# The work between attention and the group stage, spread over the last attention batches, and the halves of the normed x kept batch by batch

**Trace summary.** How to read it: one execution, slowest core, us unless ns; L and a number is a source line. 1 busy time by engine, 2 the same in 40 slices (tenths; PEclk the granted TensorE clock), 3 DMA queues, 4 the chain that set the end, 5 groups by cost and what they waited for, 6 DMA issues and landing times.

```text
span 1491.6 us, 27057 instructions
## 1 busy us (share of the span) xinstructions
PE 1312.0 (88%) x11442; PEld 615.8 (41%) x11442; DVE 1000.6 (67%) x1654; ACT 609.7 (41%) x1076; POOL 225.2 (15%) x170
## 2 busy tenths in 40 slices
PE   4799999999999999935859999997989999998788
PEld 3343434434344443322324554454434455454343
DVE  7766677676767777467866688877545777546642
ACT  5255555555556564445413333332234232332220
POOL 5576445454400000000000000000000000000000
PEclk9699999999999999967878999998999999998889
DMA  7868655565522200000213433333123343332101
GB/s 261 319 244 316 249 203 202 202 220 200 199 104 89 118 2 1 2 28 29 70 44 110 111 121 93 108 113 112 63 81 121 100 121 117 97 124 90 60 15 43
DMA packets 52632, 182.62 MB, mean 122 GB/s; under 512 B 6496, under 2 KB 6880, under 8 KB 50464
## 3 DMA queue, kind: packets, MB, share of 16 engines
q1 hardware_dynamic: 50928, 178.58, 34.7%
q0 software_dynamic: 576, 2.10, 0.4%
q10 hardware_dynamic: 1008, 0.23, 0.1%
HBM read 148.37 MB, written 32.51 MB: 121 GB/s over the span
## 4 chain that ended last, share of the span: by engine, by line
PE 66%; DVE 23%; ACT 4%; DMA 3%; issue 3%; SPq 1%; DVEq 0%; ACTq 0%
PE ps L752 14%; PE ps L593 13%; PE ps L533 6%; PE ps L580 6%; PE ps L564 6%; PE ps L676 4%; PE ps L791 3%; PE ps L882 3%; DVE arena L1505 3%; DVE arena L1502 3%; DMA arena<-norm_rows 2%; DVE arena L1310 2%; PE ps L946 1%; DVE arena L1340 1%; PE ps L659 1%
## 5 line engine op out<-in xcount | busy, mean ns | idle before, releaser
L1340 DVE TENSOR_REDUCE arena<-ps 128x1 f32<-128x802 f32 x256 | 248.4, 989 | 146.0 <-PE ps L564 144.5
L1051 ACT ACTIVATE arena<-ps 128x512 f32<-128x512 f32 (+1 forms) x416 | 228.7, 596 | 162.3 <-PE ps L580 160.2
L752 PE MATMUL ps<-arena,wh 128*128 128x512 f16 x1024 | 255.1, 406 | 10.5 <-ACT arena L1137 10.5
L752 PEld LDWEIGHTS ps<-arena,wh 128*128 128x128 f16 x1024 | 104.0, 104 | 144.8 <-issue 31.8
L580 PE MATMUL ps<-arena 104*128 104x512 f16 (+1 forms) x416 | 156.7, 388 | 0.3 <-ACT arena L1051 0.3
L593 PE MATMUL ps<-arena 128*32 128x256 f32 (+1 forms) x1664 | 134.2, 394 | 3.9 <-DVE arena L1359 3.9
L564 PE MATMUL ps<-arena 96*128 96x401 f16 x512 | 133.6, 345 | 4.6 <-issue 2.9
L593 PE MATMUL ps<-arena,ones 128*32 128x256 f32 (+1 forms) x1664 | 129.3, 383 | 0.0
L752 PE MATMUL ps<-arena,wl 128*128 128x512 f16 x512 | 121.0, 379 | 0.0
L465 POOL TENSOR_TENSOR wl<-wst,wh 128x1024 f16<-128x1024 f32 x50 | 107.4, 2148 | 4.2
L533 PE MATMUL ps<-arena 128*64 128x400 f32 (+1 forms) x512 | 103.5, 551 | 1.9 <-DVE arena L1322 1.6
(11 more groups left out here) (233 smaller groups left out, 1665.7 us busy)
## 6 DMA issues: line engine op xcount, KB each, us to landing
arena<-in_ctx SPq DMA_DIRECT2D x16, 3202.0 KB, 11.8
wst<-in_w SPq DMA_DIRECT2D x52, 512.0 KB, 7.4
wh<-w SPq DMA_DIRECT2D x46, 512.0 KB, 3.6
wl<-w SPq DMA_DIRECT2D x46, 512.0 KB, 4.5
arena<-norm_rows SPq DMA_DIRECT2D x64, 256.0 KB, 4.9
w<-wh SPq DMA_DIRECT2D x48, 256.0 KB, 4.2
w<-wl SPq DMA_DIRECT2D x48, 256.0 KB, 5.2
norm_rows<-arena SPq DMA_DIRECT2D x16, 256.0 KB, 2.0
```

What stands on the lines that cost most here:

```text
L752: last = mm(bank(j), a[:, c, j % 2, :], b[:, c, :], start=(k == 0), stop=(k == 3 * VC - 1))
L1051: f(pr[k % 2][0:nk, 512 * q:512 * q + 512], ps[0:nk, n % 2, :], ACT.Exp, scale=SC).then_inc(s_exp, 1)
L1340: V.tensor_reduce(mxp[:, n // 2, n % 2:n % 2 + 1], ps[:, o:o + 2, 0:KB], AX.XY, ALU.max).then_inc(s_itemfree, 1)
```

**Timings so far.**

| what | value |
|---|---|
| time, median of 3 runs | 1498.29 us |
| the profiled execution's own time | 1493.38 us |
| its span in the trace | 1491.6 us |
| TensorE (PE) busy | 1312.0 us (88%) |
| VectorE (DVE) busy | 1000.6 us (67%) |
| ScalarE (ACT) busy | 609.7 us (41%) |
| GpSimd (POOL) busy | 225.2 us (15%) |
| the chain that ended last, by engine | PE 66%, DVE 23%, ACT 4%, DMA 3% |

**Task.**

```python
xn = layernorm(x)                                   # x: 16 x 64 x 512, eps 1e-5
q = heads(xn @ w_q); k, v = split(ctx @ w_kv)       # 16 heads of 32; ctx: 16 x 1601 x 512, one k and v for all heads
x = x + concat(softmax(q k^T / sqrt(32)) v) @ w_concat

proj = layernorm(x) @ W_in^T                        # gate 1024, value 1024, params 64
value = silu(dw_bias + conv4(value_raw))            # depthwise over time, 4 taps
dt = clip(softplus(params[...,0] + dt_bias), 1e-4, 0.1); kd = 0.5 sigmoid(params[...,1]); A = exp(A_log)
bc = value @ W_bc^T, as 32 heads x 4 rows of 32, each row divided by (its norm + 1e-8)   # Bz, Bx, Cz, Cx
for t in 64 steps:                                  # per head and state n
    S = 1 / (1 + dt kd + dt^2 A)
    z = S (z - dt A s + dt Bz u); s = s + dt z + dt Bx u; y = Cz.z + Cx.s
x = x + ((y + skip value) silu(gate)) @ W_out^T

xf = layernorm(x); d = distance of xf to 32 prototypes; w = softmax(-d / max(|temp|, 0.1))
x = x + sum over the two nearest n of w_n/(w_1+w_2) * (A[n] (B[n] xf) + bias[n])         # rank 16
```

**Change tried.** Six of the eight concat products, the layer norm of half 0, its parameters and the coefficients of the recurrence's units 0 and 1 are issued inside batches 10 to 15 of attention, at the tiles that the new tables name; 28 steps of the recurrence run in batch 15. The values of half 0 follow right behind attention, with the last two concat products between them and four PSUM banks instead of two. The layer norm of half 1 is split and stands after the values and inside group 0, its parameters in groups 0 to 2. `xbh` and `xbl` are now written in plain order (batch by batch), and the products that read them as moving operand (`wide`, `params`) take their columns in time order, 64 elements apart. The buffers in the arena are placed anew.

```diff
-KV_AT, Q_AT, V_AT, TURN_AT = (0, 5), 9, 12, 10
+Q_AT, V_AT, TURN_AT = 9, 12, 10
 XG = ((0, 2), (2, 4), (4, 8))
 QG = [(0, 1, 0, 4), (1, 1, 0, 4), (2, 2, 0, 2), (2, 2, 2, 2)] + [(t0, 2, m, 1) for t0 in (4, 6) for m in range(4)]
 PVB, SIDE = 2, 3
 QBANK = (2, 4)
-CONST_AT = (11, 10)
+CONST_AT = (5, 10)
+CAT_AT = ((10, 4), (10, 10), (11, 4), (12, 4), (15, 3), (15, 5))
+CATBANK = (SIDE, SIDE, SIDE, SIDE, SIDE, 4, SIDE, PVB)
+LN_AT = ((11, 10), (12, 10), (13, 4), (13, 10))
+PARAM_AT, DT_AT, DAMP_AT = (14, 0), (14, 6), (14, 7)
+PART_AT = {2: (0, 1), 3: (2, 3), 4: (4, 5), 5: (6, 7), 6: (8,), 8: (9,), 9: (10, 11)}
+SPREAD_AT = {(14, 10): (0,), (14, 11): (1, 2), (14, 12): (3,), (15, 9): (4, 5), (15, 10): (6, 7)}
+SPREADBANK = (SIDE, 4, 5, 6)
+SCALE_AT = (15, 10)
+STEPS_AT = (0, 2, 2, 2, 2, 2, 2, 2, 2, 3, 3, 3, 3)
+REST = 18
...
-        def by_batch(a):
-
-            return a.rearrange("p c (t b) -> p c b t", b=HB)
+        LN = {2: (xn_b, (6, 7)), 3: (xn_b, (4, 5)), 4: (xn_c, (4, 5)), 5: (xn_c, (0, 1)), 6: (xn_b, (6, 7))}
+
+        def by_time_order(a):
+
+            return a.rearrange("p (b t) -> p t b", b=HB)
 
...
+            def cat(t):
+
+                if t == 0:
+                    weights_there(pe, 1)
+                if t < 4:
+                    side_free(pe, ("cat", t))
+                elif t == 4:
+                    pe.wait_ge(s_bcc, 4)
+                elif t == 6:
+                    pe.wait_ge(s_x1, 5)
+                pe.wait_ge(s_oh, 2 * t + 2)
+                pe.wait_ge(s_ol, 2 * t + 2)
+                w_hi, w_lo = (w[:, 1, :].rearrange("p (c n) -> p c n", c=DC) for w in (wh, wl))
+                k = 0
+                for a, b in ((oth, w_hi), (oth, w_lo), (otl, w_hi)):
+                    for c in range(DC):
+                        last = mm(bank(CATBANK[t]), a[:, c, t * P:(t + 1) * P], b[:, c, :], start=(k == 0), stop=(k == 3 * DC - 1))
+                        k += 1
+                last.then_inc(s_y, 1)
+
+            def ln_turn(i):
+
+                pe.wait_ge(ln_sems[2][2], i + 1)
+                side_free(pe, ("ln", i))
+                for c in range(DC):
+                    last = nc.tensor.transpose(bank(SIDE)[:, c * P:(c + 1) * P], xn_b[:, i % 2, c * P:(c + 1) * P], ident[:, :])
+                last.then_inc(ln_sems[2][3], 1)
+
+            def wide(half, n, v, dst, done):
+
+                s = chunk_at(half, n + v // 4)
+                if v % 4 == 0:
+                    weights_there(pe, s)
+                hi = wh[:, slot(s), :].rearrange("p (c n) -> p c n", c=DC)
+                lo = wl[:, slot(s), :].rearrange("p (c n) -> p c n", c=DC)
+                cols = slice((v % 4) * P, (v % 4 + 1) * P)
+                k = 0
+                for a, b in ((hi, xbh), (hi, xbl), (lo, xbh)):
+                    for c in range(DC):
+                        last = mm(dst.rearrange("p (t b) -> p t b", b=HB), a[:, c, cols], by_time_order(b[:, c, :]), start=(k == 0), stop=(k == 3 * DC - 1))
+                        k += 1
+                last.then_inc(done, 1)
+
+            def value_early(v):
+
+                if v == 0:
+                    pe.wait_ge(ln_sems[2][4], 4)
+                    pe.wait_ge(ln_sems[2][5], 4)
+                    pe.wait_ge(s_bcc, 8)
+                    pe.wait_ge(s_x1, 6)
+                wait(pe, s_cv, v - 3)
+                wide(0, 0, v, bank(4 + v % 4), s_vp)
+
+            def params(hf):
+
+                pe.wait_ge(ln_sems[2 + hf][4], 4)
+                pe.wait_ge(ln_sems[2 + hf][5], 4)
+                pe.wait_ge(s_cact, 2)
+                pe.wait_ge(s_cdve, 3)
+                if hf == 0:
+                    side_free(pe, ("param",))
+                xh, xl = ((xbh, xbl), (early_h, early_l))[hf]
+                k = 0
+                for a, b in ((wph, xh), (wph, xl), (wpl, xh)):
+                    for c in range(DC):
+                        last = mm(ps[64 * hf:64 * hf + 64, (SIDE, 5)[hf], :].rearrange("p (t b) -> p t b", b=HB), a[:, c, :], by_time_order(b[:, c, :]),
+                                  start=(k == 0), stop=(k == 3 * DC - 1))
+                        k += 1
+                last.then_inc(s_pp, 1)
+
+            def dt_turn(hf):
+
+                pe.wait_ge(s_dt0, hf + 1)
+                if hf == 0:
+                    side_free(pe, ("dt",))
+                own = slice(32 * hf, 32 * hf + 32)
+                for b in range(HB):
+                    bp, e = divmod(b, 2)
+                    last = mm(ps[T * e:T * e + T, (SIDE, 7)[hf], 32 * bp:32 * bp + 32], one_batch(cp[hf][own, 1, :], b),
+                              ident[own, own], start=True, stop=True)
+                last.then_inc(s_dt, 1)
+
+            def spread(u, m):
+
+                if u > 0:
+                    wait(pe, s_bcc, 4 * u + m - 1)
+                elif m == 0:
+                    pe.wait_ge(s_pdr, 1)
+                    pe.wait_ge(s_dtc, 1)
+                elif m < 3:
+                    pe.wait_ge(s_itemfree, ITEMS * B - 1)
+                else:
+                    pe.wait_ge(s_itemfree, ITEMS * B)
+                if u == 1 and m == 0:
+                    pe.wait_ge(s_bcc, 4)
+                gp, j = divmod(m, 2)
+                hf, p, th = u // SUB, u // 2 % NPASS, u % 2
+                for k in range(2):
+                    c0 = (PG * p + 2 * gp + k) * P
+                    last = mm(ps[:, 6 + m % 2 if u else SPREADBANK[m], HC * k:HC * (k + 1)], (sel_1, sel_a)[j][0:96, c0:c0 + P],
+                              pd[0:96, hf, j, HC * th:HC * (th + 1)], start=True, stop=True)
+                last.then_inc(s_bc, 1)
 
...
+                    if (b, kt) in CAT_AT:
+                        cat(CAT_AT.index((b, kt)))
+                    if (b, kt) in LN_AT:
+                        ln_turn(LN_AT.index((b, kt)))
+                    if (b, kt) == PARAM_AT:
+                        params(0)
+                    if (b, kt) == DT_AT:
+                        dt_turn(0)
+                    for use in SPREAD_AT.get((b, kt), ()):
+                        spread(use // 4, use % 4)
+
+
             for hf in range(2):
...
+                if hf == 0:
+                    for v in range(4):
+                        value_early(v)
+                    cat(6)
+                    cat(7)
+                    for v in range(4, VC):
+                        value_early(v)
+                    pe.wait_ge(s_cv, 6)
+                    layer_norm(3, range(2))
+                    pe.wait_ge(s_x1, 8)
...
+                    if hf == 0 and g == 0:
+                        bc(0, 0)
+                        bc(0, 1)
+                        bc(0, 2)
+                        layer_norm(3, range(2, 4))
+                        bc(0, 3)
+                        values(0)
+                        ss(0)
+                        params(1)
+                        continue
...
-                        f(by_batch(hi_t)[:, :, 2 * i:2 * i + 2, :], src.rearrange("p c (b t) -> p c b t", b=2), ACT.Copy,
+                        f(hi_t[:, :, i * P:(i + 1) * P], src, ACT.Copy,
                           scale=XS).then_inc(hi, 1)
...
+            def ln_normal(i):
+
+                dve.wait_ge(s_rstd, i + 1)
+                wait(dve, ln_sems[2][3], i - 1)
+                V.tensor_scalar(xn_b[:, i % 2, :], x[:, i, :], mv[:, i, 0:1], rstd[:, i:i + 1], ALU.subtract,
+                                ALU.mult).then_inc(ln_sems[2][2], 1)
+
+            def ln_lo(i):
+
+                dve.wait_ge(ln_sems[2][4], i + 1)
+                src = ps[:, SIDE, :].rearrange("p (c t) -> p c t", c=DC)
+                cols = slice(i * P, (i + 1) * P)
+                last = V.scalar_tensor_tensor(xbl[:, :, cols], src, XS, xbh[:, :, cols], ALU.mult, ALU.subtract)
+                last.then_inc(ln_sems[2][5], 1)
+
...
+            def params(hf, part):
+
+                own, low = slice(32 * hf, 32 * hf + 32), slice(32 - 32 * hf, 64 - 32 * hf)
+                y, dt, r, kd = (cp[hf][own, j, :] for j in range(4))
+                pr_ = prod[hf][own, :]
+                if part == 0:
+                    dve.wait_ge(s_pe1, 2 * hf + 2)
+                    link(V.tensor_scalar(y, y, 0.11, None, ALU.min))
+                    link(V.tensor_scalar(r, y, LOG1P[-1], None, ALU.mult))
+                if 1 <= part <= 4:
+                    for c in LOG1P[-2::-1][2 * part - 2:2 * part]:
+                        link(V.scalar_tensor_tensor(r, r, c, y, ALU.add, ALU.mult))
+                if part == 4:
+                    V.tensor_scalar(dt, r, 1e-4, 0.1, ALU.max, ALU.min).then_inc(s_dt0, 1)
+                if part == 5:
+                    dve.wait_ge(s_dt0, hf + 1)
+                    link(V.scalar_tensor_tensor(r, kd, 0.5, dt, ALU.mult, ALU.mult))
+                    V.memset(pr_[:, 0:HB], 1.0)
+                    if hf == 0:
+                        V.memset(growth, 1.0)
+                if part == 6:
+                    link(V.tensor_scalar(pr_[:, HB:HB + HT], r, 1.0, None, ALU.add))
```

(184 more changed lines are left out.)

378 lines of the change are left out of this document (186 added, 192 removed).

**Outcome.** The kernel now needs 15.6% more time.

The changed kernel took 1730.25 us (median of 4 runs, 1729.15 to 1733.37) against 1497.44 us before: a ratio of 1.1559, with a 95% interval of 1.1531 to 1.1587. The profiled execution's span is 1727.4 us, 235.8 us more than before.

What follows compares the result with a forecast made beforehand. The chip was taken to wait in a line around attention's end, with TensorE setting the pace later. Groups 41 us earlier, more for first vectors, less about 14 us, left some 43 us: 1455 us, range 1430 to 1540 us.

Steps and rivals of the forecast that it cites:

- counter-case: Value and gate products: columns 64 elements apart read at half rate, 32 tiles gain up to 89 us, near 1540 us; slower 0.42.
- a gain of 43 us: Whole kernel: groups begin 41 us earlier, first vectors gain more, parameters give back about 14 us; some 43 us remain.
- The terms behind attention: Between attention and groups: two concat tiles (5 us) and eight value tiles (22 us), paced by the convolution, need some 33 us.
- the recurrence steps done ahead: Last attention batch: 28 recurrence steps done there, so the first vectors gain more than the groups' 41 us; no size given.
- the second half's parameters in the first groups: Groups 0 and 1: the second half's parameters, now placed there, give back about 14 us of the gain.
- The term that failed: End of attention: about 28 us later than 620.25 us, plus 7 us of VectorE delay, so at 655 us.
- 28 us of TensorE's work: Attention batches: six concat tiles (about 16 us) and norm, half the parameters and coefficient spreads (12 us) delay attention's end.
- 7 us of stalls: Batch 14: VectorE delays the maxima, adding 7 us to the end of attention.

**Why the prediction was wrong.**

**The main cause.** The value, gate and parameter products of the changed kernel read their moving f16 columns 128 bytes apart, and TensorE then takes 862 ns for a product of 512 columns where it took 218 ns for adjacent ones. The changed kernel with that step alone taken out, everything else kept (its values and gates permuted), took 1488.47 us instead of 1730.25 us: the reading costs 241.8 us (239 us by the ratios to the kernel before, 1.1559 and 0.9961), more than the whole loss of 232.8 us. From the other side, the old order with the spaced reading alone took 1719.25 us, 15% above the kernel before.

**Where the forecast gave the reading no price.** Its sum let the spaced columns be read at full pace and came to 1455 us; a slower reading stood only in its counter-case. That choice is the step that failed first: the price left out measured 241.8 us. It rested on no row, for the profile before shows no f16 operand read so, and the only rows that bore on it, weight loads of 64 spaced f32 columns at 217 ns against 135 ns for adjacent ones, spoke against it.

**Where the forecast did price it, the size was off.** Its counter-case took half the pace, 89 us for 32 tiles, and a time near 1540 us. The count of tiles was right and so was the cause it named, but a tile went from 2.78 us to 10.34 us, almost four times as long: 7.56 us more on each of 32 tiles is 242 us. A ratio of two mean times of f32 weight loads (217 to 135 ns, taken as half the pace) had been carried over to moving f16 columns. Tried one pattern to a tile, the pace followed the number of different stretches of 16 bytes: four columns to a stretch took 227 ns a product, two took 432 to 450 ns, one 869 to 918 ns, and runs of eight adjacent columns, the runs as far apart as the single columns of the change, 225 ns. The low granted clock of these stretches is not the cause: products of the change follow 859 ns apart at 1.00 and 860 ns apart at 0.50.

The Trainium skill's page "Advanced Engine Details and Errata", section "SBUF Cachelines", says that SBUF works in lines of 16 bytes and that at least two hits on a line are needed to hide its latency. The tiles agree with the 16 bytes; they do not agree with two hits being enough for f16 columns, as two to a stretch took twice the time of adjacent ones (432 to 450 ns against 217 ns) and only four came close to it (227 ns).

**What the order does by itself.** The forecast was a gain of 43 us; without the spaced reading it gained about 6 us (ratio 0.9961, 0.9937 to 0.9986). The terms behind attention held. Groups begin 34.6 us after the end of attention, where 33 us were forecast. From there to the first group's vectors it is 43.8 us instead of 63.7 us, 19.9 us less; the forecast gave no number for the recurrence steps done ahead, but its sum needs 16 us. Of the 16.6 us by which the first vectors lead the kernel before, 13.7 us are gone by the third group's vectors, where 14 us were forecast for the second half's parameters in the first groups; that these parameters are what takes them was not tried by itself. The term that failed is the end of attention: 655 us was forecast, and it came at 698.29 us. The forecast added 28 us of TensorE's work and 7 us of stalls; batches 5 to 15 grew by 76.7 us. Attention so ended 43 us later than forecast, as much as the whole gain that was forecast. These places are read from one execution of that kernel, which took 1496.04 us.

- Batches 5 to 9 grew by about 22 us in that kernel from work that the forecast left out altogether: pieces of constants, moved there, stand on VectorE ahead of the unpacking of q, for which TensorE waits before it turns v (16.7 us in five batches, 4.6 us before). The rest shows as a lower granted clock, 0.92 instead of 0.97, at which the same products kept TensorE busy for 184.07 us instead of 174.03 us. Moving only the constants four batches later took the kernel from 1488.47 to 1474.92 us, and those batches back to 179.1 us from 201.6 us (at 0.98); batches 10 to 13, where the constants went, gave 8.6 us of it back.
- Batches 10 to 13 grew by 22.9 us, from 129.0 to 151.9 us: TensorE was busy for 143.78 us instead of 129.1 us, with the concat tiles and turns that were moved there, and idle for the other 8 us, 6.1 us of that waiting for maxima from VectorE.
- Batch 14 grew by 23.4 us, from 28.1 to 51.5 us, and TensorE's busy time only from 26.13 to 37.51 us, at a granted clock of 0.83 (0.94 before): its idle time grew from 2.0 to 14.0 us, 12.0 us of it in waits for maxima, coefficients and exponentials of VectorE and ScalarE, which also worked on the damping parameters there. The allowance of 7 us for it was too small. No run took these parameters out of the batch, so their share is read from the trace alone and is not shown by an experiment.
- Batch 15 grew by 8.4 us, from 21.6 to 30.0 us, and TensorE's busy time there from 19.60 to 26.25 us, with two of the moved concat tiles in it.

**The rival cause.** The other explanation of the loss was the new order itself, with its work in full batches. It does not hold: writing the halves in time order, as before, and keeping the new order took 1510.39 us, 1.06% above the kernel before: the writing with spaced elements takes ScalarE 2469 ns against 597 ns for a tile and VectorE 2 x 1402 ns against 680 ns, and with it batches 10 to 13 were 18 us longer than with plain writing. So of the two ways to get the columns into time order, one pays for spaced writes in full batches and the other, far more, for spaced reads.

**What to carry to other kernels.**

Where a transposition must happen somewhere, count how often each side touches its data: here eight tiles, each written once in two halves, stand against 34 products of twelve reads each, so the spaced access costs less on the write, though in full batches not nothing. On the read, four columns to 16 bytes (a step of 2) and runs of eight cost almost nothing; a kernel that uses this to put the columns in time order was not tried. When work is moved into batches where TensorE is full, list what every other engine gets in each batch and what stands behind it in program order; its waits come on top of TensorE's sum. A cheap operation without a row of its own in the profile deserves one measured tile before it is put on 34 products.

**What the runs showed of the hardware that was not expected.**

- In these runs the cost of moving f16 columns goes by the stretches of 16 bytes that a product touches: 1.7 to 1.8 ns for each (432 to 450 ns over 256, 862 to 918 ns over 512). At four columns to a stretch it is almost gone (227 ns against 217 ns for adjacent ones): 128 stretches at 1.7 to 1.8 ns are an estimated 218 to 230 ns.
- The granted clock fell to its lower level, 1.2 GHz, in stretches of spaced reading, although the profile shows TensorE busy all the time (39.00 of 39.00 us at 0.51), and the pace of the spaced products was the same at both levels (859 ns, most of them at 1.00, and 860 ns at 0.50). The Trainium skill's page "TensorE: Matmul & The Clock Gate", in its part on the clock gate, says that the gate follows how busy the engine was; the busy column here does not show the fall, as these products count as busy although they follow four times as far apart as adjacent ones.
- What comes behind such a stretch can start at the low clock. Batch 14 took 60.0 us with the spaced parameter product and 51.5 us with adjacent columns. Of the 8.5 us, almost 6 us are the product itself (10.44 us against 4.49 us); the 14.5 us behind it ran at 0.80, the 14.2 us behind the adjacent one at 1.00.
